# Values products in batches of key tiles, a ring of columns, a common pool of turning banks

### What does this kernel compute?

```python
attn = jnp.einsum('bhqd,bhkd->bhqk', q, k) * scale
allowed = (j <= i) & (i - j < WINDOW)          # the other layer: causal only
attn = jnp.where(allowed, attn, -jnp.inf)
attn = jax.nn.softmax(attn, axis=-1)
out = jnp.einsum('bhqk,bhkd->bhqd', attn, v)
```

### Which lines change?

Values products are issued for two key tiles at once (three and two where there are five); the exponentials live in one ring of 1536 columns, where a cell takes as many columns as it has, instead of three fixed buffers of 512. The two tiles of a pair of rotated rows are turned in one step, in a bank of the common pool, which now has six. The turns of the minima read 128 columns instead of 12 (the buffer is padded with zeros). The planner gets other durations and other hand-over times between engines, and counts hand-over times in the urgency too.

```diff
-CELLS = 3
+RING_COLUMNS = 1536
...
+    LATE = {"PE": 0.2, "DVE": 0.14, "ACT": 0.14, "POOL": 0.1}
...
-            urgent[x] = st.cost + max([urgent[y] for y in followers[x]], default=0)
+            urgent[x] = st.cost + max([urgent[y] + (0.0 if steps[y].engine == st.engine else self.LANDING[x[0]]
+                                                    if st.engine == "SP" else self.LATE[st.engine])
+                                       for y in followers[x]], default=self.AHEAD.get((x[0], x[-1]), 0.0))
...
-                                            else 0.12) for y in steps[x].after], default=0.0)
+                                            else self.LATE[steps[y].engine]) for y in steps[x].after], default=0.0)
...
-    BANKS = (0, 1, 2, 3, 7)
+    BANKS = (0, 1, 2, 3, 6, 7)
...
+    def place_cells(self):
...
+        self.batches, self.batch_of, self.column, self.freed_by = {}, {}, {}, {}
+        at, held = 0, []
+        for g, h in self.units:
+            cells = self.query_cells(g, h)
+            sizes = (3, 2) if len(cells) == 5 else (2,) * (len(cells) // 2)
+            ends = [sum(sizes[:n + 1]) for n in range(len(sizes))]
+            for n, end in enumerate(ends):
+                self.batches[g, h, n] = cells[end - sizes[n]:end]
+                for t, a, e in self.batches[g, h, n]:
+                    if at + e - a > RING_COLUMNS:
+                        at = 0
+                    over = [x for x, y, z in held if y < at + e - a and z > at]
+                    held = [x for x in held if x[0] not in over]
+                    self.column[g, h, t], self.batch_of[g, h, t] = at, (g, h, n)
+                    self.freed_by[g, h, t] = self.batch_of[over[-1]] if over else None
+                    held.append(((g, h, t), at, at + e - a))
+                    at += e - a
...
-                add(("proj", j, t), "PE", 0.66, rows,
+                add(("proj", j, t), "PE", 1.29, rows,
...
-        add(("logits", b), "PE", 1.8, ("z_take", 1, 1, b))
-        add(("top", b), "DVE", 2.6, ("logits", b), self.known("place", b - 1))
+        add(("logits", b), "PE", 5.6, ("z_take", 1, 1, b))
+        add(("top", b), "DVE", 1.15, ("logits", b), self.known("place", b - 1))
...
                 elif kind == "turn":
-                    t = x[2]
-                    pe.wait_ge(s.added, n + 1)
-                    if t % 2 == 0 and n:
-                        pe.wait_ge(s.rest_done, n // 2)
-                    for a in range(2):
-                        ins = pe.transpose(turned_bank()[:, a, P * (t % 2):P * (t % 2) + P], u.rot[n % 2][:, a, :], u.id32[:, :])
+                    for y in range(2):
+                        pe.wait_ge(s.added, 2 * n + y + 1)
+                        for a in range(2):
+                            ins = pe.transpose(turned_bank(g, x[2])[:, a, P * y:P * y + P], u.rot[y][:, a, :], u.id32[:, :])
...
                     for t in range(4):
-                        ins = pe.transpose(rows_bank(x)[:, P * t:P * t + P], u.mparts[n % 2][:, t, :], u.id16[:, :])
+                        ins = pe.transpose(rows_bank(x)[:, P * t:P * t + P], u.mparts[n % 2][:, 3 * HG * t:3 * HG * t + P], u.id16[:, :])
...
-                    for h in range(HG):
-                        ins = pe.matmul(u.ot[32 * h:32 * h + 32, a:e], u.v[:, g % 4, t, (HD + 1) * h:(HD + 1) * h + 32],
-                                        probs_of(x[1:])[:, h, a - BANK * h2:e - BANK * h2], start=(t == t0), stop=True,
-                                        tile_position=(0, 32 * h), skip_group_check=True)
+                    for t, a, e in plan.batches[x[1:]]:
+                        cell = (g, h2, t)
+                        if plan.edges(cell, a, e):
+                            pe.wait_ge(s.cleared, order[("clear",) + cell] + 1)
+                        else:
+                            pe.wait_ge(s.exp_done, order[("power",) + cell + (plan.pieces(g, a, e)[-1],)] + 1)
+                        for h in range(HG):
+                            ins = pe.matmul(u.ot[32 * h:32 * h + 32, a:e], u.v[:, g % 4, t, (HD + 1) * h:(HD + 1) * h + 32],
+                                            probs_of(cell, a, e)[:, h, :], start=(t == t0), stop=True,
+                                            tile_position=(0, 32 * h), skip_group_check=True)
...
-                    i = plan.cells.index((g, h2, t))
-                    if i >= CELLS and heads[0] == 0:
-                        act.wait_ge(s.pv_done, i - CELLS + 1)
+                    freed = plan.freed_by[g, h2, t]
+                    if freed and heads[0] == 0:
+                        act.wait_ge(s.pv_done, order[("values",) + freed] + 1)
```

More of the change, by code:

```diff
@@ L170, in arrange @@
                     if x in issue_of:
-                        bank_free[self.bank[issue_of[x]]] = end + 0.12
+                        bank_free[self.bank[issue_of[x]]] = end + self.LATE[engine]
             if not moved:
@@ L195 @@
 class Plan(Planner):
-    BANKS = (0, 1, 2, 3, 7)
-    TAKEN_BY = {"proj": "store", "fetch": "refill", "max": "reduce", "rows": "lines", "exp": "power", "out": "divide",
+    BANKS = (0, 1, 2, 3, 6, 7)
+    TAKEN_BY = {"proj": "store", "fetch": "refill", "max": "reduce", "rows": "lines", "exp": "power", "out": "divide", "turn": "rest",
                 "back": "keep",
@@ L266, in pieces, with final_values @@
         return [(tuple(range(k, k + n)), a, e) for k in range(0, HG, n)]
+    def final_values(self, g, h):
+        return ("values",) + self.batch_of[g, h, self.query_cells(g, h)[-1][0]]
+    def place_cells(self):
[16 more added lines that the diff above has]
+                    at += e - a
     def describe(self):
@@ L280, in describe @@
         turned, i = [], 0
-        self.cells = [(g, h, t) for g, h in units for t, a, e in self.query_cells(g, h)]
+        self.place_cells()
         for b in range(1, B):
@@ L294, in prep @@
                 n = NT * j + t
-                add(("proj", j, t), "PE", 0.66, rows,
+                add(("proj", j, t), "PE", 1.29, rows,
                     name("load", 2 * j - 1, 1, 5, None) if t == 0 else None,
[L297 to L301, removed]
+                    self.final_values(2 * j - 3, 1) if j >= 2 else None)
+                add(("rotate", j, t), "DVE", 0.6, ("proj", j, t), name("add", *divmod(n - 2, NT)) if n >= 2 else None)
+                add(("store", j, t), "ACT", 0.2, ("rotate", j, t), self.final_values(2 * j - 3, 1) if j >= 2 else None)
+                add(("add", j, t), "POOL", 0.88, ("rotate", j, t), name("turn", *divmod(n // 2 - 1, 4)) if n >= 2 else None)
                 if t % 2:
@@ L337, in unit @@
             if h and not windowed[g]:
-                add(("least", g, h), "DVE", 0.28, last)
+                add(("least", g, h), "DVE", 0.1, last)
                 last = ("least", g, h)
@@ L341, in unit @@
                 name("rows", *before(mine, 2)) if before(mine, 2) else None)
-            add(("rows", g, h), "PE", 0.25, ("parts", g, h))
-            add(("lines", g, h), "ACT", 0.6, ("rows", g, h), name("spread", *before(mine, 2)) if before(mine, 2) else None)
+            add(("rows", g, h), "PE", 0.23, ("parts", g, h))
+            add(("lines", g, h), "ACT", 0.52, ("rows", g, h), name("spread", *before(mine, 2)) if before(mine, 2) else None)
             add(("spread", g, h), "SP", 0.5, ("lines", g, h))
@@ L349, in softmax @@
             for t, a, e in cells:
-                i = self.cells.index((g, h, t))
+                freed = self.freed_by[g, h, t]
                 for x in self.pieces(g, a, e):
                     n, w = len(x[0]), e - a
-                    add(("exp", g, h, t, x), "PE", 0.03 + n * w * 0.00042, ("spread", g, h))
-                    add(("power", g, h, t, x), "ACT", 0.18 + n * w * 0.00085, ("exp", g, h, t, x),
-                        name("values", *self.cells[i - CELLS]) if i >= CELLS else None)
+                    add(("exp", g, h, t, x), "PE", n * (0.003 + w * 0.000417), ("spread", g, h))
+                    add(("power", g, h, t, x), "ACT", 0.09 + n * w * 0.00083, ("exp", g, h, t, x),
+                        ("values",) + freed if freed else None)
                 edges = self.edges((g, h, t), a, e)
@@ L359, in softmax @@
                         ("power", g, h, t, x))
[L360 to L363, removed]
+                b = self.batch_of[g, h, t]
+                if t == self.batches[b][-1][0]:
+                    add(("values",) + b, "PE", 0.24 + sum(e - a for t, a, e in self.batches[b]) * 0.00167,
+                        *[("clear", g, h, t) if self.edges((g, h, t), a, e) else ("power", g, h, t, self.pieces(g, a, e)[-1])
+                          for t, a, e in self.batches[b]], name("collect", g - 1, h), ("store", g // 2, NT - 1))
+            add(("collect", g, h), "ACT", 0.53, ("values",) + b, name("out", g - 1, h))
+            add(("out", g, h), "PE", 0.435, ("collect", g, h),
```

(79 more changed lines are left out.)

101 lines of the change are left out of this document (46 added, 55 removed).

### Where does the old version spend its time?

One profiled execution on the slowest core, in us unless ns is written; L12 is line 12 of the kernel. 1 busy time (PEld: TensorE's weight loads), 2 busy tenths in 40 slices (PEclk: granted clock), 3 DMA queues, 4 the chain that ended last, 5 costly groups with the idle time before them and its releaser, 6 DMA issues. The chain is left out here.

```text
span 2046.3 us, 33038 instructions
## 1 busy us (share of the span) xinstructions
PE 1785.6 (87%) x10804; PEld 1077.4 (53%) x10804; DVE 1026.1 (50%) x2373; ACT 899.2 (44%) x1855; POOL 826.0 (40%) x1247
## 2 busy tenths in 40 slices
PE   4889668999999979999989999999709999999980
PEld 2557445556546645545655644444406666666660
DVE  2556444876746877575678777776410000111115
ACT  2454324375665537476444656566403222222212
POOL 4552346442247563224747324322452334433220
PEclk9899889999999999999999999999859999999995
DMA  5600155212144503124540314131141333333115
GB/s 159 93 10 1 41 84 74 33 32 32 63 63 64 105 2 49 15 64 66 90 76 2 56 50 58 19 52 64 42 131 28 72 80 82 82 78 80 23 18 172
DMA packets 92019, 123.12 MB, mean 60 GB/s; under 512 B 14049, under 2 KB 62113, under 8 KB 91697
## 3 DMA queue, kind: packets, MB, share of 16 engines
q1 hardware_dynamic: 77520, 104.19, 25.3%
q0 software_dynamic: 14336, 16.83, 4.9%
HBM read 44.65 MB, written 25.56 MB: 34 GB/s over the span
## 5 line engine op out<-in xcount | busy, mean ns | idle before, releaser
L968 ACT ACTIVATE b_probs<-b_psum 128x512 f32<-128x512 f32 (+3 forms) x896 | 430.7, 548 | 254.7 <-PE b_psum L839 235.6
L1213 DVE TENSOR_REDUCE b_mneg<-b_psum 128x2 f32<-128x384 f32 (+5 forms) x608 | 338.8, 593 | 150.4 <-PE b_psum L826 138.0
L1304 POOL TENSOR_SCALAR_AFFINE_SELECT b_probs<-b_probs 128x512 f32<-128x512 f32 (+1 forms) x400 | 239.6, 610 | 318.8 <-ACT b_probs L968 308.0
L826 PE MATMUL b_psum<-b_qk 96*128 96x192 bf16 (+4 forms) x1280 | 307.8, 300 | 6.0 <-DVE b_before L1185 1.7
L839 PE MATMUL b_psum<-b_qk 99*128 99x192 bf16 (+5 forms) x1344 | 279.4, 291 | 23.6 <-DMA b_qk<-b_mrow 9.2
L854 PE MATMUL b_psum<-b_probs,b_v 128*32 128x192 f32 (+4 forms) x2688 | 235.0, 425 | 8.5 <-issue 5.3
L1589 DVE TENSOR_TENSOR b_ye<-b_psum,b_b2b 128x512 f32<-128x512 f32 x32 | 22.1, 692 | 428.8 <-PE b_psum L1544 428.8
L1568 ACT ACTIVATE b_hid<-b_psum,b_b 128x512 f32<-128x512 f32 x128 | 87.9, 687 | 318.1 <-PE b_psum L1535 316.0
L1544 PE MATMUL b_psum<-b_w,b_hid 128*128 128x256 f32 x1024 | 222.4, 379 | 0.8 <-ACT b_hid L1568 0.8
L1535 PE MATMUL b_psum<-b_xgt,b_w 128*128 128x512 f32 x512 | 221.8, 594 | 0.0
L1497 POOL DMA_INDIRECT before_last_norm<-b_ye,b_ids x64 | 99.5, 1555 | 300.8 <-DMA before_last_norm<-b_ye,b_ids 164.5
(11 more groups left out here) (206 smaller groups left out, 2444.5 us busy)
## 6 DMA issues: line engine op xcount, KB each, us to landing
b_qk<-b_split SPq DMA_DIRECT2D x372, 128.0 KB, 5.0
b_w<-in_W SPq DMA_DIRECT2D x16, 1024.0 KB
b_src<-in_x SPq DMA_DIRECT2D x4, 1024.0 KB, 5.8
before_last_norm<-b_early SPq DMA_DIRECT2D x4, 1024.0 KB, 4.8
b_o<-before_last_norm SPq DMA_DIRECT2D x4, 1024.0 KB, 5.3
before_last_norm<-b_o SPq DMA_DIRECT2D x4, 1024.0 KB
normed<-b_y SPq DMA_DIRECT2D x4, 1024.0 KB
b_rows<-before_last_norm SPq DMA_DIRECT2D x8, 512.0 KB, 7.7
```

The source lines that it names most:

```text
L826: ins = pe.matmul(out[:, i, :], q[0:KS, h, P * t:P * t + P], q[0:KS, HG + h, a:e], start=not last, stop=True, skip_group_check=True)
L968: act.activation(probs_of((g, h2, t))[:, heads[0]:heads[-1] + 1, a - BANK * h2:e - BANK * h2], bank, ACT.Exp, scale=SCALE).then_inc(s.exp_ ...
L1213: dve.tensor_reduce(out, in_bank(("max",) + x[1:], heads, e - a), AX.X, ALU.max, negate=True).then_inc(s.max_read, 1)
L1304: ins = pool.affine_select(out=block, in_=block, pattern=[[0, HG], [1 if ahead else -1, z - y]], compare_op=ALU.is_ge, fill=none, base=y - ...
```

### How long did it take before?

| | before |
|---|---|
| time, median of 3 runs (us) | 2048.51 (2046.11 to 2050.54) |
| span of the profiled execution (us) | 2046.3 |
| TensorE matmul busy (us) | 1785.6 (87%) |
| VectorE busy (us) | 1026.1 (50%) |
| ScalarE busy (us) | 899.2 (44%) |
| GpSimd busy (us) | 826.0 (40%) |

### What was predicted before the run?

TensorE was taken to bound the attention, with the experts untouched. From 2048.5 us, 28 for batching overheads and 8 for idle times came off, giving 2012 us, 8 in 10 between 1980 and 2042.

### What happened to the run time?

The edit saved 2.8% of the run time.

The changed kernel takes 1988.58 us (median of 4 runs, 1987.26 to 1997.5), the kernel before 2047.31 us beside it (2045.1 to 2050.54). The ratio is 0.9718, with a 95% interval from 0.9694 to 0.9741: about 58 us less.

A forecast was written before the change was run, and what follows sets the result against it.

The forecast's parts named there:

- should remove some short idle times: 8 us: Attention order: sixth bank in the common pool and projections planned at 1.29 instead of 0.66 save 8 us of idle time.
- 80% of the overheads' 35 us counted as time, 28 us: Values products: batching removes about 35 us of TensorE overhead; with little slack there, 80% counts as time, 28 us.
- the 176 forecast: Values products: 336 cells become 160 batches, so 176 overheads go, each 0.15 to 0.25 us beyond the cell's columns.
- the forecast 26 to 44: Values products: removing 176 overheads of a lone cell takes 26 to 44 us off, say 35.
- The rival, that exponentials wait for the batch before, TensorE runs dry between batches and the order places the chains worse: Attention, ring of three wide cells: 0.15 us lost per batch, 15 us in chains, about 2053 us; slower given 0.11.
- Nothing for pair turns and full-width minima turns by themselves: Turns of rotated rows and minima in the attention: they change few columns, so no direct gain was counted.

### Why was the prediction right in direction and range, and where its step was off?

**What was foreseen.** TensorE bounds the attention, and the change would free some of it. The kernel went from 2047.31 to 1988.58 us, inside the range of 1980 to 2042 and past the forecast of 2012: 58 us less instead of 36.

**The main cause of the 58 us is the order of the work**: a sixth PSUM bank in the pool that the order can use, and new durations in the planner (the trace has 1.30 us for a projection, and the planner now counts 1.29 instead of 0.66). Giving the turning of rotated rows its own bank again, with five left in the pool, makes the changed kernel 36 us slower (2024.53 us); with lone cells and the former durations the same step costs 51 us (2066.49 against 2015.43). Putting the former durations and hand-over times back into the changed kernel makes it 46 us slower (2034.85 us); with lone cells it costs 16 us (2015.43 against 1999.87), and in the kernel before the new durations alone bring only 10 to 12 us (2035.9). So the parts don't add up; step by step, from the kernel before, one way goes +19 us (ring, pair turns, full-width minima turns; 2066.49, 21 us above the kernel before that ran beside it), -51 (sixth bank in the pool), -16 (durations), -11 (batches; 1988.58). Two durations moved by 0.01 us already change the time by 9 us (1997.49, one try), so each of these numbers is unsure by at least that.

**The step that was mis-sized: "should remove some short idle times: 8 us"** for the sixth bank and the new order. What stands behind this term was the largest part: 36 to 51 us for the bank and 10 to 46 for the durations, by what else is there. The projections' duration alone, 0.66 instead of 1.29 us, makes the changed kernel 28 us slower (2016.09 us): up to eight projections in a row hold TensorE 10.4 us, while ScalarE works 1.70 us of 10.5, and 21 of the 28 us are lost by the 33rd projection, where these rows are. The kernel before has at most five in a row and does not lose the time there, so this shows what one duration can cost and not where the 58 us come from. Hand-over times of 0.12 us, with none of them and no landing time of a transfer in the urgency, make the changed kernel 16 us slower (2005.02 us); TensorE's wait for the minima rows is then 16.0 us instead of 4.7, while its idle time as a whole is only 5 us longer. The prediction knew that a duration was wrong by a factor of two and gave it a part of 8 us, with TensorE 97% busy in the middle.

**The step that was too large: 80% of the overheads' 35 us counted as time, 28 us.** The overhead itself was sized well. Two cells of 512 columns in one batch take 1.86 us instead of 2.00; batches cut the unbroken rows of values products from 302 to 152 (324 in the kernel before), close to the 176 forecast; and the values products' busy time fell by 29 us with the rest of the change in place (229.7 us with lone cells, 200.4 with batches), 0.20 us for each, within the forecast 26 to 44 in all. But with lone cells the changed kernel took 1999.87 us, only 11 more, hardly beyond chance. Batches took 25 us off TensorE's busy time and put 10 us of idle time in, largely before the second scores, those with keys on the partitions (6.4 us of idle time with lone cells, 15.0 with batches). So the forecast of 2012 came near with one term too large and one far too small, and that it erred by only 23 us is in part luck. The Trainium skill, "TensorEngine Tiling (Array Packing)", Key Properties, says that a change of tiling mode drains TensorE; the 0.14 us of a pair agree with a cost at each change, though no run here tells the drain from the load of weights.

**The rival, that exponentials wait for the batch before, TensorE runs dry between batches and the order places the chains worse**, came true in the time under the former durations: there batches made the kernel 19 us slower (2015.43 us with lone cells, 2034.85 with batches). Of its mechanism the last part shows most. The exponentials' wait for the ring rose only from 3.2 to 8.8 us, and TensorE's idle time before values products fell from 12.8 to 7.4; before the second scores it rose from 23.5 to 33.2. The new durations turned the loss round.

**Nothing for pair turns and full-width minima turns by themselves** held in that they bring no gain, as far as it was tried: with lone cells, former durations and five banks, what is left of the change took 2066.49 us, 21 us above the kernel before.

**What stays open:** which part of those 21 us belongs to pair turns, which to the ring, which to chance; whether the bank is worth so much as one more in the pool or because turns are not tied to one bank; by which waits the new durations help the kernel before; and whether batches bring the kernel after more than chance.

### What carries over to other kernels?

Where a planner sets the order, compare its durations with the trace first: one product costed at half its time cost the changed kernel 28 us, more than taking the overhead off 336 others brought (11 us). A PSUM bank that one step owns is worth offering to all: here it gave 36 to 51 us with TensorE 87% busy. And measure how far an order moves the time by chance, with a duration off by 0.01 us, before a few microseconds are put down to a cause.

### What did the runs show of the hardware?

TensorE's busy time is not a constant of its work: with the same 10804 matmuls, the same values products (199.6 and 200.4 us) and a granted clock of 0.940 and 0.939, it was 1760.5 us with the turns' own bank and 1737.5 without. So an engine that is 95% busy can still have time to give: between 500 and 1250 us its busy time went from 711 to 719 us, while its matmuls rose from 4907 to 5200. The Trainium skill, "TensorE: Matmul & The Clock Gate", Step-by-step: what each phase is for, says that the drain of a matmul overlaps the next one in a stream, and that an isolated matmul cannot hide it; the values rows agree on the overlap, with 1.92 us recorded for a pair that held TensorE 1.86 us.
